# Three norms' statistics on ScalarE, expert weights read at a register address, new orders

## The edit

For the norms O, D and E of each sequence, `bn_stats`, `bn_aggr` and the addition of eps leave VectorE. ScalarE makes the sum of each tile (a Copy pass with an accumulated output), then the negated mean, then the sum of squared deviations (a Square pass with the negated mean as bias), then the variance plus eps. The passes write their elements to a scratch tile. VectorE adds the negated mean where it subtracted the mean. The tiles `w2s` and their 42 copies are gone: TensorE loads the expert's number into a register and reads the second weight block in `big` at that address. The orders of all engines are new; GpSimd sets one more constant.

```diff
-    "O.dve": ["st%d" % t for t in range(T)] + ["mv%d" % t for t in range(T)] + ["eps"] + ["h%d" % t for t in range(T)],
+    "O.dve": ["h%d" % t for t in range(T)],
+    "O.acts": ["s%d" % t for t in range(T)] + ["nm"] + ["q%d" % t for t in range(T)] + ["ve"],
...
     "act": (
-        "T0.1 T0.4 T0.6 T1.1 T1.4 B0.0 B0.2 B0.4 B0.6 T1.6 T2.1 C0.1 B1.0 T2.4 B1.2 B1.4 T2.6 T3.1 O0.3 B1.6 T3.4 "
-        "C1.1 D0.4 B2.0 B2.2 H0.1 B2.4 T3.6 O1.3 B2.6 E0.1 E0.2 C2.1 D1.4 H1.1 B3.0 B3.2 O2.3 F0.4 F0.8 F0.16 "
+        "T0.1 T0.4 T0.6 T1.1 B0.0 B0.2 B0.4 T1.4 B0.6 T1.6 T2.1 C0.1 B1.0 T2.4 O0.0 B1.2 T2.6 B1.4 O0.3 T3.1 B1.6 "
+        "T3.4 C1.1 D0.0 B2.0 B2.2 D0.4 O1.0 H0.1 B2.4 O1.3 T3.6 B2.6 E0.1 E0.2 D1.0 E0.4 C2.1 D1.4 H1.1 O2.0 O2.3 "
...
-        w2s = [sb("w2s%d" % i, [P, FF]) for i in range(WAYS)]
...
+        ajunk = {x: sb("ajunk" + x, [P, T, P]) for x in "ODE"}
...
             def section_O(b, ph):
                 if ph == 1:
-                    wait(pool, "O.dve.eps", b)
+                    wait(pool, "O.acts.ve", b)
...
                 if ph == 3:
                     p = room(pe, "K.down", n)
-                    wait(pe, "K.dve.w2", n)
+                    wait(pe, "Z.dve.ei", g)
+                    for k in range(E if n == 0 else 0):
+                        pe.wait_ge(s_ew[k], 32)
+                    e = pe.value_load(eid[g][0:1, j:j + 1], min_val=0, max_val=E - 1)
                     wait(pe, "K.act.ht", n)
                     for c in range(FC):
                         last = pe.matmul(p[:, 0:D], hid[n % 2][:, c * P:(c + 1) * P],
-                                         w2s[n % WAYS][:, c * D:(c + 1) * D], start=(c == 0), stop=(c == FC - 1))
+                                         big[:, bass.ds(e * FF + (E * FF + c * D), D)], start=(c == 0), stop=(c == FC - 1))
                     did(last, "K.pe2.down", n)
...
+            def statistics(name, b, src, sums, nm, ve, used):
+
+                wait(act, "%s.acts.q%d" % (name, T - 1), b - 1)
+                for t in range(T):
+                    did(act.activation(ajunk[name][:, t, :], src[:, t, :], ACT.Copy, accum_out=sums[:, 0, t:t + 1]), "%s.acts.s%d" % (name, t), b)
+                wait(act, "%s.acts.s%d" % (name, T - 1), b)
+                if used:
+                    wait(act, used, b - 1)
+                did(act.activation(nm[:], sums[:, 0], ACT.Copy, scale=-1.0 / D), name + ".acts.nm", b)
+                wait(act, name + ".acts.nm", b)
+                for t in range(T):
+                    did(act.activation(ajunk[name][:, t, :], src[:, t, :], ACT.Square, bias=nm[:, t:t + 1], accum_out=sums[:, 1, t:t + 1]),
+                        "%s.acts.q%d" % (name, t), b)
+                wait(act, "%s.acts.q%d" % (name, T - 1), b)
+                wait(act, name + ".pool.rstd", b - 1)
+                did(act.activation(ve[:], sums[:, 1], ACT.Identity, scale=1.0 / D, bias=epst[:]), name + ".acts.ve", b)
...
+                if ph == 0:
+                    wait(act, "C.dve.o1", b)
+                    statistics("O", b, o, sm_o, nm_o, ve_o, None)
...
+                if ph == 0:
+                    wait(act, "O.dve.h3", b)
+                    statistics("D", b, h[:, b * T:(b + 1) * T, :], sm_d, nm_d, ve_d, "D.dve.x3")
...
+                if ph == 4:
+                    wait(act, "E.dve.res", b)
+                    statistics("E", b, res, sm_e, nm_e, ve_e, "E.dve.g3")
...
                 if ph == 2:
                     wait(dve, "E.dve.h3", b - 1)
-                    normalise("D", b, hb, mv_d, rstd_d, xn_d)
+                    wait(dve, "D.pool.rstd", b)
+                    for t in range(T):
+                        did(dve.tensor_scalar(xn_d[:, t, :], hb[:, t, :], nm_d[:, t:t + 1], rstd_d[:, t:t + 1],
+                                              ALU.add, ALU.mult), "D.dve.x%d" % t, b)
...
-                    wait(dve, "E.dve.res", b)
-                    statistics("E", b, res, stat_e, mv_e, ve_e[:])
-                    for t in range(T):
-                        did(dve.scalar_tensor_tensor(res[:, t, :], res[:, t, :], mv_e[:, t, 0:1], lnw[:, 0, :],
-                                                     ALU.subtract, ALU.mult), "E.dve.g%d" % t, b)
+                if ph == 5:
+                    wait(dve, "E.acts.ve", b)
+                    for t in range(T):
+                        did(dve.scalar_tensor_tensor(res[:, t, :], res[:, t, :], nm_e[:, t:t + 1], lnw[:, 0, :],
+                                                     ALU.add, ALU.mult), "E.dve.g%d" % t, b)
...
                     did(dve.tensor_copy(w1s[n % WAYS][:], big[:, bass.ds(e * FF, FF)]), "K.dve.w1", n)
-                    wait(dve, "K.pe2.down", n - WAYS)
-                    did(dve.tensor_copy(w2s[n % WAYS][:], big[:, bass.ds(e * FF + E * FF, FF)]), "K.dve.w2", n)
```

More of the change, by code:

```diff
@@ L60 @@
     "O.act": ["oT"],
-    "O.dve": ["st%d" % t for t in range(T)] + ["mv%d" % t for t in range(T)] + ["eps"] + ["h%d" % t for t in range(T)],
+    "O.dve": ["h%d" % t for t in range(T)],
+    "O.acts": ["s%d" % t for t in range(T)] + ["nm"] + ["q%d" % t for t in range(T)] + ["ve"],
     "O.pool": ["rstd"],
-    "D.dve": ["st%d" % t for t in range(T)] + ["mv%d" % t for t in range(T)] + ["eps"] + ["x%d" % t for t in range(T)],
+    "D.dve": ["x%d" % t for t in range(T)],
+    "D.acts": ["s%d" % t for t in range(T)] + ["nm"] + ["q%d" % t for t in range(T)] + ["ve"],
     "D.pool": ["rstd", "hb"],
@@ L72 @@
     "E.act": ["ht%d" % c for c in range(FC)],
-    "E.dve": ["res"] + ["st%d" % t for t in range(T)] + ["mv%d" % t for t in range(T)] + ["eps"]
-    + ["g%d" % t for t in range(T)] + ["h%d" % t for t in range(T)],
+    "E.dve": ["res"] + ["g%d" % t for t in range(T)] + ["h%d" % t for t in range(T)],
+    "E.acts": ["s%d" % t for t in range(T)] + ["nm"] + ["q%d" % t for t in range(T)] + ["ve"],
     "E.pool": ["rstd"],
@@ L113 @@
     "K.dve2": ["y"],
-    "K.dve": ["w1", "w2"],
+    "K.dve": ["w1"],
     "K.pe": ["up"],
@@ L127 @@
     "sp": (
-        "V0.0 V1.0 V2.0 V3.0 V4.0 V5.0 V6.0 V7.0 X0.0 X1.0 X2.0 X3.0 X4.0 X5.0 W0.0 W1.0 X6.0 X7.0 W2.0 X8.0 X9.0 "
-        "X10.0 W3.0 W4.0 W5.0 W6.0 W7.0 W8.0 W9.0 W10.0 U0.0 U1.0 U2.0 U3.0"),
+        "V0.0 V1.0 V2.0 V3.0 V4.0 V5.0 V6.0 V7.0 X0.0 X1.0 X2.0 X3.0 X4.0 X5.0 X6.0 X7.0 X8.0 X9.0 X10.0 W0.0 "
+        "W1.0 W2.0 W3.0 W4.0 W5.0 W6.0 W7.0 W8.0 W9.0 W10.0 U0.0 U1.0 U2.0 U3.0"),
     "pool": (
[2 rows of a table removed]
[2 rows of a table added]
         "F3.3 I2.1 R1.3 R2.3 I3.1 R3.3 Y0.0 Y1.0 Y2.0 Y3.0"),
     "pe": (
[16 rows of a table removed]
-    "act": (
[12 rows of a table removed]
-    "dve": (
[16 rows of a table removed]
[16 rows of a table added]
+    "act": (
[12 rows of a table added]
+    "dve": (
[16 rows of a table added]
 }
@@ L315, in lm_tower @@
         rstd_a = few("rstd_a", [P, T])
-        stat_d = few("stat_d", [P, T, 6])
-        mv_d = few("mv_d", [P, T, 2])
+        nm_d = few("nm_d", [P, T])
+        sm_d = few("sm_d", [P, 2, T])
         ve_d = few("ve_d", [P, T])
@@ L323, in lm_tower @@
         rstd_i = few("rstd_i", [P, 2, T])
-        stat_o = few("stat_o", [P, T, 6])
-        mv_o = few("mv_o", [P, T, 2])
+        nm_o = few("nm_o", [P, T])
+        sm_o = few("sm_o", [P, 2, T])
         ve_o = few("ve_o", [P, T])
         rstd_o = few("rstd_o", [P, T])
-        stat_e = few("stat_e", [P, T, 6])
-        mv_e = few("mv_e", [P, T, 2])
+        nm_e = few("nm_e", [P, T])
+        sm_e = few("sm_e", [P, 2, T])
         ve_e = few("ve_e", [P, T])
@@ L432, in lm_tower @@
         one = few("one", [P, 1])
+        epst = few("epst", [P, 1])
         bank = [ctx.enter_context(nc.psum_tensor("bank%d" % i, [P, S], F32)) for i in range(8)]
@@ L624, in _ @@
             pool.memset(one[:], 1.0).then_inc(s_const, 1)
+            pool.memset(epst[:], EPS).then_inc(s_const, 1)
             pool.memset(qkv[:, :, 3 * D:3 * D + 1], 1.0).then_inc(s_const, 1)
-            pool.wait_ge(s_const, 10)
+            pool.wait_ge(s_const, 11)
             for cols, step in ((blk[:, 0:D].rearrange("p (g c) -> p g c", c=HD0), 1), (blk[:, D:].unsqueeze(2), 1)):
@@ L630, in _ @@
                                    pattern=[[-HD0, HEADS0], [0, w]], channel_multiplier=1).then_inc(s_const, 1)
-            pool.wait_ge(s_const, 12)
+            pool.wait_ge(s_const, 13)
             for cols in (blk[:, 0:D].rearrange("p (g c) -> p g c", c=HD0), blk[:, D:].unsqueeze(2)):
@@ L670, in section_D @@
                 if ph == 1:
-                    wait(pool, "D.dve.eps", b)
+                    wait(pool, "D.acts.ve", b)
                     did(pool.tensor_tensor(rstd_d[:], ve_d[:], mhalf[:, 0], ALU.pow), "D.pool.rstd", b)
@@ L689, in section_E @@
                 if ph == 5:
-                    wait(pool, "E.dve.eps", b)
+                    wait(pool, "E.acts.ve", b)
                     did(pool.tensor_tensor(rstd_e[:], ve_e[:], mhalf[:, 0], ALU.pow), "E.pool.rstd", b)
@@ L1079, in _ @@
             tables(LN_EXP)
```

(15 more changed lines are left out.)

## The computation

```python
h = tok_ref(x)                              # three embedding tables, gated
h = h + L0_attn_ref(layernorm(h))           # ends in a norm (O): (out-mu)*rsqrt(var+eps)*g+b, then out_w
h = h + L0_ffn_ref(layernorm(h))            # layernorm (D); res = x + W2m relu(W1m x), norm (E) of res
h = h + L1_attn_ref(layernorm(h))           # rms norm, 8 causal linear-attention heads
h = h + L1_ffn_ref(layernorm(h))            # 8 experts, top 2 per token:
#   h1 = gelu(xf @ w1[e] + b1[e]); y = h1 @ w2[e] + b2[e]; out += combine[:, e] * y
```

## Baseline

| | |
|---|---|
| median of 3 runs | 431.7 us (431.57 to 431.94) |
| profiled execution | 431.93 us, span 430.2 us |
| TensorE busy | 384.3 us (89%) |
| VectorE busy | 312.9 us (73%) |
| ScalarE busy | 214.1 us (50%) |
| GpSimd busy | 136.1 us (32%) |
| chain that ended last | PE 60%, DVE 16%, issue 9%, POOL 6%, ACT 5%, DMA 3% |
| copies to `w2s`, L1714 | x42, 17.9 us, mean 427 ns |
| matmuls from `w2s`, L1061 | x336, 44.2 us, idle before 0.0 us |

### Its profile

How to read it: one execution, slowest core, us unless ns; L and a number is a source line. 1 busy time by engine, 2 the same in 40 slices (tenths; PEclk the granted TensorE clock), 3 DMA queues, 4 the chain that set the end, 5 groups by cost and what they waited for, 6 DMA issues and landing times.

```text
span 430.2 us, 8910 instructions
## 1 busy us (share of the span) xinstructions
PE 384.3 (89%) x2864; PEld 300.9 (70%) x2864; DVE 312.9 (73%) x989; ACT 214.1 (50%) x456; POOL 136.1 (32%) x139
## 2 busy tenths in 40 slices
PE   2564759988999999999999999779999999999995
PEld 1343648566447876568854887337999999999994
DVE  1477988878998967979799696988437675553744
ACT  1217484763482662452355233443366865666542
POOL 6781032341320320404174013733001030007772
PEclk9998797999899999999999999969999999999999
DMA  5999700000000000000005500101212112211342
GB/s 142 315 385 412 302 0 2 2 2 0 2 1 2 2 0 2 1 2 2 2 30 190 221 2 0 49 21 45 57 57 74 45 51 61 82 46 50 98 118 75
DMA packets 24022, 31.72 MB, mean 74 GB/s; under 512 B 4377, under 2 KB 18720, under 8 KB 22696
## 3 DMA queue, kind: packets, MB, share of 16 engines
q1 hardware_dynamic: 21416, 25.63, 17.1%
q0 software_dynamic: 2560, 5.52, 4.4%
HBM read 18.16 MB, written 12.98 MB: 72 GB/s over the span
## 4 chain that ended last, share of the span: by engine, by line
PE 60%; DVE 16%; issue 9%; POOL 6%; ACT 5%; DMA 3%; POOLq 0%; DVEq 0%
PE bank L1053 8%; PE bank L1061 8%; PE bank L927 5%; PE bank L979 3%; PE bank L956 3%; PE bank L874 3%; PE bank L894 3%; PE bank L940 2%; POOL vv L735 2%; PE bank L964 2%; PE bank L921 2%; DMA arena<-in_tables,idx 2%; PE bank L972 2%; POOL arena L601 2%; PE bank L1016 2%
## 5 line engine op out<-in xcount | busy, mean ns | idle before, releaser
L1266 ACT ACTIVATE arena<-bank,arena 128x128 f32<-128x128 f32 x168 | 48.0, 370 | 33.4 <-PE bank L1053 33.4
L1061 PE MATMUL bank<-w2s,arena 128*128 128x128 f32 x336 | 44.2, 275 | 0.0
L719 POOL DMA_INDIRECT dealt<-xy,arena x28 | 29.9, 1069 | 35.1 <-DVE arena L1653 27.6
L1061 PEld LDWEIGHTS bank<-w2s,arena 128*128 128x128 f32 x336 | 41.0, 192 | 0.1
L927 PE MATMUL bank<-xT_f,wq 128*128 128x512 f32 x64 | 32.2, 644 | 0.4 <-DVE vv L1512 0.2
L1714 DVE COPY w2s<-big 128x512 f32 x42 | 17.9, 427 | 18.9 <-PE bank L1061 18.7
L1712 DVE COPY w1s<-big 128x512 f32 x42 | 18.0, 428 | 11.4 <-issue 5.1
L710 POOL TENSOR_TENSOR arena<-arena 128x8 f32<-128x8 f32 x4 | 7.0, 1743 | 60.8 <-DVE arena L1558 60.8
L927 PEld LDWEIGHTS bank<-xT_f,wq 128*128 128x128 f32 x64 | 12.8, 207 | 16.7 <-issue 13.4
L1544 DVE TENSOR_TENSOR arena<-bank,causal 128x512 f32<-128x512 f32 x32 | 20.4, 683 | 4.1 <-PE bank L940 4.1
L1523 DVE TENSOR_TENSOR_SCAN lb<-la 128x512 f32<-128x512 f32 x16 | 19.5, 1217 | 2.0 <-ACT la L1205 2.0
(11 more groups left out here) (284 smaller groups left out, 1002.6 us busy)
## 6 DMA issues: line engine op xcount, KB each, us to landing
dealt<-lb SPq DMA_DIRECT2D x7, 1024.0 KB, 13.1
big<-in_tv SPq DMA_DIRECT2D x2, 2048.0 KB
big<-in_ew SPq DMA_DIRECT2D x16, 256.0 KB, 5.7
arena<-dealt SPq DMA_DIRECT2D x20, 64.0 KB, 1.8
experts_out<-arena SPq DMA_DIRECT2D x5, 256.0 KB, 2.4
wq<-in_wq SPq DMA_DIRECT2D x1, 1024.0 KB, 18.2
out<-h SPq DMA_DIRECT2D x4, 256.0 KB, 2.6
u<-dealt SPq DMA_DIRECT2D x8, 64.0 KB, 1.7
```

Of the source, the lines that this page charges most:

```text
L719: pool.indirect_dma_start(xs[b // LEAD], bass.IndirectOffsetOnAxis(ap=goal[b][:, k, t:t + 1], axis=0), xy[b % 2][:, t, :], None).then_inc( ...
L1061: last = pe.matmul(p[:, 0:D], hid[n % 2][:, c * P:(c + 1) * P], w2s[n % WAYS][:, c * D:(c + 1) * D], start=(c == 0), stop=(c == FC - 1))
L1266: last = act.activation(hid[n % 2][:, c * P:(c + 1) * P], of("K.up", n)[:, c * P:(c + 1) * P], ACT.Gelu, bias=eb1[:].rearrange("p e c -> p ...
```

## Timing with the edit

New time over old: 1.0089, so slower.

The changed kernel takes 435.85 us (median of 10 runs, 433.69 to 437.13) beside 431.73 us before (10 runs, 430.96 to 432.83): a ratio of 1.0089, 95% interval 1.007 to 1.0107. It is slower by 4.1 us. The profiled execution took 436.02 us, with a span of 434.3 us.

The account below looks back on a forecast made before the run. The prediction took alternating VectorE and ScalarE, with TensorE following, as the bound before about 125 us, and full TensorE from 360 to 400 us. It summed 431.7 - 4 + 1.5 = 429.2 us, range 421 to 438.

Parts of the forecast that it names:

- about 4 us of the 11 to survive as TensorE idle time removed before 125 us: Before 125 us: of some 11 us of statistics taken off VectorE, about 4 us were expected as gain.
- the alternation of the engines: Before about 125 us, VectorE and ScalarE taking turns with TensorE following was said to bound the kernel.
- The size of a set: One set of statistics on ScalarE, eight summing passes plus two small ones, was estimated at 4.4 us.
- the growth of each link: Each link through D and E was to grow by about 3 us, with later ScalarE work queued behind it.
- the relief of VectorE: Twelve sets, 16 us, leave VectorE; about eight belong before 150 us, so some 11 us come off there.
- Its loads: TensorE's register load for each tile, partly hidden by queued matmuls, was put at 1.5 us in all.
- the way to a slower kernel: Register loads stall full TensorE 0.2 us each, 8 us; longer ScalarE chains halve the early gain: 438 us. Slower had chance 0.38.
- their removal gives nothing: The 42 copies of second halves, 18 us of VectorE, lie where TensorE is full; removing them alone gains nothing.
- a lost half of the gain to the longer chains: In the slower case, ScalarE's longer chains were to use up half of the early gain.

## Afterwards

### Why the prediction was wrong

**The main cause.** A set of statistics takes 3.5 us on ScalarE (70.74 to 74.25 us) and took 1.34 us on VectorE, and the early sets stand in the chain that feeds TensorE. With the four squaring passes left out of each of the twelve sets, all else as changed, the kernel took 432.73 us instead of 435.85: 3.1 of the 4.1 us lost hang on the length of the sets. Whether the waiting for a set or the delay of ScalarE's other work weighs more was not settled, as that run shortens both. The remaining 1 us lies behind 263 us in that run's trace (167.8 us to the end, 165.9 before), where the orders are new too; its cause stays open.

**The step that failed: "about 4 us of the 11 to survive as TensorE idle time removed before 125 us".** The prediction named the alternation of the engines, but its sum took VectorE, busy 22.24 of 25 us between 50 and 75 us, as the engine that bounds that stretch, and counted what comes off it as gain. Between 25 and 125 us VectorE was relieved of 12.3 us (86.49 us before, 74.23 after), and TensorE did less, not more: 77.55 us for 79.73. What bounded the stretch was the alternation of the engines sequence by sequence, each waiting for the other in a fixed order. In the kernel after, the set of O for the second sequence stands on ScalarE from 79.0 to 82.4 us, ahead of a ReLU of the first that TensorE waits for, and the set of E for the first from 100.68 to 104.1 us, where VectorE waits for it. The second sequence's transposes for its feed-forward layer then start at 107.67 us instead of 103.46, and the first sequence's second attention 2.9 us later (1.9 us later in the trace of a run with the same early phases, which shows how far single traces agree). From 170 us on TensorE is full (94.00 of 94 us up to 264), so that time doesn't come back. The Trainium skill, Perfetto Trace Analysis, section Optimizing Scalar/DVE Operations, says that if VectorE is saturated, moving some work to ScalarE may make sense. In this trace VectorE was busy 86.49 of 100 us and not saturated, and the kernel with the move took 4.1 us more.

**The size of a set.** It was put at 4.4 us and measured 3.5; the growth of each link was put at 3 us and measured 2.2. These terms erred to the high side and don't explain the miss. They were set against the relief of VectorE as a discount, where the chain had to be followed from link to link.

**The orders.** The prediction gave the new phase orders no term. With the register address in all four, the times are: old orders and VectorE's sets 432.1 us; old orders and ScalarE's 457.7; new orders and VectorE's 439.2; new orders and ScalarE's 435.9. ScalarE's sets in the old orders cost 25.6 us, and the new orders win back 21.9. In the two mixed corners the sets were put into the orders by hand, so their sizes hold for those places only.

**The register address.** Its loads were put at 1.5 us, and at 8 us in the way to a slower kernel. Put alone into the kernel before, with the copies gone, it gave 432.12 us beside 431.71, ratio 1.0002 (0.9989 to 1.0015). That the copies lay where TensorE is full, so that their removal gives nothing, agrees with that.

**The other side.** The way to a slower kernel that was named, 438 us, had the right sign, but charged most of it to register loads, which cost nothing measurable here, and only a lost half of the gain to the longer chains, which are the cause. That the stated range reached up to the measured time is owed to a cost that wasn't there.

### What to carry to other kernels

A busy share of 86% on one engine doesn't make it the bound where several engines take turns: follow the chain through the work that is moved, and price each link at its length on the new engine and at its place in that engine's order. A move between engines and the orders made for it have to be taken or undone together, as undoing one alone here was worse than either whole. To test a length, shorten the work in place, with engine and order kept; moving it back changes everything around it.

### What was not expected of the hardware

- An accumulated pass over a 128 x 128 tile on ScalarE is two instructions here, 0.31 us and a read of the accumulator of 0.20 us that begins shortly before the pass ends; with a bias from a tile the pass is 0.40 us. Four plain ones take 1.3 us (70.74 to 72.00) and four with a bias 1.7 us (72.28 to 73.93).
- TensorE's loads of a register for a matmul's address cost nothing that could be measured where TensorE is full: with 42 of them, and 42 copies on VectorE less, the kernel took 432.12 us beside 431.71, and TensorE was busy 54.96 of 55 us among the routed experts.
- Behind the same short waits of TensorE the granted clock fell in one trace and not in another. The first two rows are from the changed kernel, the last two from a run with the same phases up to there and the late part in the old orders (start, us, what, and the idle time before it):

```profile
83.34 0.35 PE L869 MATMUL bank<-arena,g2r 128*128 128x1 f32 x2 [1.26 <-ACT ht L1201]
84.38 5.34 PE L878 MATMUL bank<-big,arena 128*32 128x512 f32 x32 [0.69 <-DVE gb L1488]
83.79 0.35 PE L867 MATMUL bank<-arena,g2r 128*128 128x1 f32 x2 [1.26 <-ACT ht L1199]
84.84 3.64 PE L876 MATMUL bank<-big,arena 128*32 128x512 f32 x32 [0.69 <-DVE gb L1486]
```

TensorE waited 1.26 and 0.69 us in both. The 32 matmuls then took 5.34 us in the first, where the mean granted clock from 84 to 90 us was 0.72, so in part at the lower of its two levels, 1.2 GHz and not 2.4; in the second they took 3.64 us, with the granted clock at 1.00. The Trainium skill, TensorE: Matmul & The Clock Gate, section What's actually happening, has the throttled clock as the default that activity releases; the fall in the first trace (5.34 us) agrees with it, and the second (3.64 us) shows that waits like these need not bring one. So up to 1.7 us between two single traces can be the clock alone.
